# Making the scores of the next sequence inside the second feed-forward

**Profiler page.** The page is one execution under the profiler, slowest core; times in us unless marked ns, Lnnn a source line. Parts: engine busy times, 40 slices in busy tenths (PEclk is TensorE's granted clock), DMA queues, the critical chain, the costliest instruction groups (busy, mean ns, idle before and its releaser), DMA issues. The chain is left out here.

```text
span 2455.4 us, 23528 instructions
## 1 busy us (share of the span) xinstructions
PE 2015.6 (82%) x7248; PEld 961.7 (39%) x7248; DVE 1940.3 (79%) x2558; ACT 1233.4 (50%) x1763; POOL 962.8 (39%) x534
## 2 busy tenths in 40 slices
PE   5787888978788787887888878888887878968888
PEld 2353243522445234352344523444243442524424
DVE  2868968689676996769977698777977779786896
ACT  4227842277323874148631586315853168432683
POOL 3333912348032570326604175040840419304292
PEclk9999989999899998998999999999999999999999
DMA  3002000020000300003000120002100021000200
GB/s 102 1 18 54 16 19 1 18 60 9 19 1 18 69 1 19 1 17 69 1 19 1 37 50 1 19 0 58 28 1 19 1 60 26 1 19 18 52 17 18
DMA packets 36228, 58.59 MB, mean 24 GB/s; under 512 B 7200, under 2 KB 26912, under 8 KB 36064
## 3 DMA queue, kind: packets, MB, share of 16 engines
q1 hardware_dynamic: 36064, 56.60, 9.2%
HBM read 14.64 MB, written 8.39 MB: 9 GB/s over the span
## 5 line engine op out<-in xcount | busy, mean ns | idle before, releaser
L616 POOL TENSOR_TENSOR arena<-arena 128x1024 f32<-128x1024 f32 x200 | 467.9, 2361 | 284.6 <-DVE arena L1267 263.2
L601 POOL TENSOR_TENSOR arena<-arena 128x1024 f32<-128x1024 f32 x96 | 227.7, 2376 | 696.5 <-DVE arena L1068 597.0
L1267 DVE TENSOR_TENSOR_SCAN arena<-PS,arena 128x1024 f32<-128x1024 f32 x144 | 321.3, 2272 | 5.9 <-issue 4.8
L1672 PE MATMUL PS<-arena,phasesum 128*32 128x512 f32 x832 | 304.5, 633 | 0.4 <-ACT arena L845 0.4
L1416 PE MATMUL PS<-arena,headsum 128*32 128x512 f32 x672 | 191.7, 659 | 93.1 <-DVE arena L970 93.1
L649 ACT ACTIVATE h<-xs,neg_mr,rstd 128x256 f32<-128x256 f32 x192 | 99.6, 589 | 318.3 <-DVE neg_mr L954 318.3
L1399 PE MATMUL PS<-arena,wqkv 128*128 128x512 f32 x432 | 215.7, 631 | 37.0 <-ACT arena L690 27.9
L970 DVE TENSOR_TENSOR arena<-arena 128x1024 f32<-128x1024 f32 x168 | 201.4, 1246 | 3.8
L804 ACT ACTIVATE PS<-arena,theta 128x1024 int32<-128x1024 f32 x128 | 142.8, 1116 | 96.1 <-DVE arena L1207 54.7
L1366 PE MATMUL PS<-hT,w_in_q 128*128 128x512 f32 x256 | 141.7, 700 | 45.5 <-ACT arena L814 45.5
L1072 DVE TENSOR_TENSOR arena<-PS,arena 128x1024 f32<-128x1024 f32 x112 | 134.0, 1221 | 49.4 <-PE PS L1500 38.4
(11 more groups left out here) (188 smaller groups left out, 4052.8 us busy)
## 6 DMA issues: line engine op xcount, KB each, us to landing
arena<-arena SPq DMA_DIRECT2D x256, 128.0 KB, 2.4
x_in<-in_x_dram SPq DMA_DIRECT2D x9, 1024.0 KB, 5.3
out_dram<-arena SPq DMA_DIRECT2D x8, 1024.0 KB, 4.8
wqkv<-in_Wqkv_dram SPq DMA_DIRECT2D x1, 768.0 KB, 6.8
kernelof<-const_kernelof_dram SPq DMA_DIRECT2D x1, 512.0 KB, 6.2
xs<-in_W_in_q_dram SPq DMA_DIRECT2D x1, 512.0 KB, 8.0
mask<-const_mask_dram SPq DMA_DIRECT2D x1, 384.0 KB, 6.1
arena<-const_spread_dram SPq DMA_DIRECT2D x1, 384.0 KB, 6.2
```

Of the source, the lines that this page charges most:

```text
L601: pool.tensor_tensor(prods[:, u % NPROD], prods[:, u % NPROD], prods[:, (u - 1) % NPROD], ALU.add)\
L616: pool.tensor_tensor(g[:, part], g[:, part], qpT[:, q], ALU.mult).then_inc(done, 1)
L1267: dve.tensor_tensor_scan(g[:, a], flat, trig_ring[n % 3][:, a], 0.0, ALU.mult, ALU.add)\
L1672: mm = pe.matmul(PS[a:a + 32, 6 + hf], phasesum[:], num_ring[n % NNUM][:, part, HALF * hf:HALF * hf + HALF], start=(mh == 0 and part == 0) ...
```

**Old kernel.**

| what | value |
|---|---|
| median of 3 runs | 2459.07 us |
| profiled execution, its span | 2457.17 us, 2455.4 us |
| busy: TensorE, VectorE, ScalarE, GpSimd | 2015.6, 1940.3, 1233.4, 962.8 us |
| their shares of the span | 82%, 79%, 50%, 39% |
| mean granted TensorE clock | 0.939 of full speed |

**Task.**

```python
x = x + attn_a(layernorm(x))        # attn_a adds layernorm(x) itself a second time
x = x + ffn(layernorm(x))
x = x + attn_b(layernorm(x))
x = x + ffn(layernorm(x))

# attention A, 8 heads of 32: every token sees 12 offsets (0, 1, 2, 4, ... 1024)
sc = einsum('bhsd,bhskd->bhsk', qh, kg) / sqrt(d)      # the "scores"
w = softmax(where(valid, sc, -inf))
tele = einsum('bhsk,bhskd->bhsd', w, vg)               # the "values"
conv_h = depthwise causal convolution of v, 7 taps
fq, fk = elu(qh) + 1, elu(kh) + 1
low = (fq @ (fk.T @ vh)) / (fq . fk.sum + 1e-6)
out = (tele + conv_h + low) @ Wo
# attention B: prefix sums of exp(score) * cos/sin(k * theta), read out by q, silu, @ W_out ("phase")
# feed-forward
r = sigmoid((mu_r*x + (1-mu_r)*x_prev) @ W_r.T)
k = relu((mu_k*x + (1-mu_k)*x_prev) @ W_k.T) ** 2
out = r * (k @ W_v.T)
```

**Patch.** The scores of sequence n+1 are made in the second feed-forward of sequence n. GpSimd makes the products of offsets 0 to 2 at the end of `phase`; VectorE makes the other 18 between the steps of the feed-forward, and also the first softmax and two of the four elu steps. The sums take up to four offsets at once, one in each strip of 32 partitions (`SCORE_GROUPS`), so there are 6 where there were 11. The second softmax, the transposes of fk and v (`fkv_tile`), the sum of fk and v (`kv_sum`) and the two other elu steps stand at the head of `ripple` or among its values. The first sequence's scores are made ahead of the loop, and the last pass of the loop makes scores that nobody reads. The buffers that now live at once are laid out anew, and the transposed h uses banks 4 to 7 in place of 0 to 3. The diff, cut to its core:

```diff
-ELU_AT = (2, 4, 6, 8)
+NPOOL = 3
+SCORE_GROUPS = ((0, 1, 2, 3), (4, 5, 6, 7), (8, 9), (10, 11, 12, 13), (14, 15, 16, 17), (18, 19, 20))
...
+        def gate_bank(f, tp):
+            return 2 + tp % 2 if f == 1 else tp
...
+            def score(seq, u):
+                if u == 0:
+                    pool.wait_ge(qkv_sb, nth(seq, qkv_sb, 12))
+                b = PAD - OFFS[u]
+                pool.tensor_tensor(prods[:, u], qT[:, :, 0:HALF], kT[:, :, b:b + HALF], ALU.mult).then_inc(qk_pool, 1)
...
+            for u in range(NPOOL):
+                score(0, u)
             with pool.Fori(0, NSEQ) as seq:
                 ripple(seq)
                 rstd_of(seq, 1)
                 rstd0_of(seq + 1)
                 rstd_of(seq, 2)
                 phase(seq)
+                pool.wait_ge(turn_ready, nth(seq, turn_ready, NUNIT))
+                pool.wait_ge(ibc_psum, nth(seq, ibc_psum, 4))
+                score(seq + 1, 0)
+                clear_pads()
+                pool.wait_ge(pads_ready, nth(seq + 1, pads_ready, 1))
+                for u in range(1, NPOOL):
+                    score(seq + 1, u)
...
+            def exp_part(seq, e):
+                c = e % 2
+                if e == 0:
+                    act.wait_ge(xh_ready, nth(seq, xh_ready, 2))
+                src = kT[:, c, PAD:PAD + S] if e < 2 else qT[:, c]
+                act.activation((fkT if e < 2 else fqT)[:, c], src, ACT.Exp)
+            def relu_part(seq, e):
+                c = e % 2
+                src = kT[:, c, PAD:PAD + S] if e < 2 else qT[:, c]
+                if e >= 2:
+                    act.wait_ge(elu_ready, nth(seq, elu_ready, e - 1))
+                act.activation(relus[:, c], src, ACT.Relu).then_inc(exp_ready, 1)
+            def scores_out(seq, hf):
+                act.wait_ge(qk_summed, nth(seq, qk_summed, 21 if hf else 10))
+                if hf == 1:
+                    act.wait_ge(stok_psum, nth(seq, stok_psum, 1))
+                act.activation(sT, PS[:, 0], ACT.Copy).then_inc(sT_ready, 1)
...
                 middle_part(seq, 0)
-                act.wait_ge(qk_summed, nth(seq, qk_summed, 21))
-                act.activation(sT, PS[:, 0], ACT.Copy).then_inc(sT_ready, 1)
+                fkv_out(range(4))
                 evacuate_w3T(seq, 0, 0)
+                fkv_out((4, 5))
                 evacuate_w3T(seq, 0, 1)
                 softmax_exp(seq, 1)
+                fkv_out((6, 7))
+                for e in (2, 3):
+                    exp_part(seq, e)
+                    relu_part(seq, e)
...
+                if f == 1:
+                    relu_part(seq + 1, 0)
+                    relu_part(seq + 1, 1)
                 keys(1)
+                if f == 1:
+                    scores_out(seq + 1, 0)
                 gates(1)
+                if f == 1:
+                    softmax_exp(seq + 1, 0)
+                    high_part(seq + 1, 0)
+                    scores_out(seq + 1, 1)
...
+                exp_part(seq + 1, 0)
+                exp_part(seq + 1, 1)
...
+            exp_part(0, 0)
+            exp_part(0, 1)
+            relu_part(0, 0)
+            relu_part(0, 1)
+            scores_out(0, 0)
+            softmax_exp(0, 0)
+            high_part(0, 0)
+            scores_out(0, 1)
...
+            def score(seq, u):
+                hf, o = (0, u) if u < 10 else (1, u - 10)
+                a = HALF * hf
+                if u == NPOOL:
+                    dve.wait_ge(qkv_sb, nth(seq, qkv_sb, 12))
+                    dve.wait_ge(pads_ready, nth(seq, pads_ready, 1))
+                    dve.wait_ge(qk_pool, nth(seq, qk_pool, 1))
+                if u >= NPROD:
+                    dve.wait_ge(qk_summed, nth(seq, qk_summed, u - NPROD + 1))
+                b = PAD + a - OFFS[o]
+                dve.tensor_tensor(prods[:, u % NPROD], qT[:, :, a:a + HALF], kT[:, :, b:b + HALF],
+                                  ALU.mult).then_inc(qk_prod, 1)
...
-                for u in range(21):
-                    scores(u)
-                    if u in ELU_AT:
-                        elu(ELU_AT.index(u))
-                    if u == 13:
-                        soft_max(0)
-                    if u == 14:
-                        soft_norm(0)
-                    if u == 16:
-                        soft_split(0)
-                    if u == 18:
-                        low_state()
-                dve.wait_ge(qk_summed, nth(seq, qk_summed, 21))
...
-                soft_max(1)
+                soft_split(0)
+                soft_max(seq, 1)
                 for o in range(NO + 1):
                     values(0, o)
                     own_add(0, o)
                     if o == 1:
-                        soft_norm(1)
+                        soft_norm(seq, 1)
                     if o == 2:
+                        low_state()
+                        elu(seq, 2)
+                    if o == 3:
+                        elu(seq, 3)
+                    if o == 5:
                         low_z()
-                    if o == 4:
+                    if o == 6:
...
+            def last_ffn(seq):
+                def ahead(us):
+                    for u in us:
+                        score(seq + 1, u)
+                for hf in range(2):
+                    for tp in (2 * hf, 2 * hf + 1):
+                        residual(seq, 2, tp, wout_psum, WOUT_BANK[tp])
+                    moments(seq, 3, xs, hf)
+                    ahead((3 + hf,))
+                    shift_of(seq, 3, hf)
+                mix_keys(seq, 1, 0)
+                mix_gates(seq, 1, 0)
+                ahead((5, 6, 7))
+                mix_keys(seq, 1, 1)
+                mix_gates(seq, 1, 1)
+                ahead((8, 9))
+                ffn_out(seq, 1, 0)
+                ffn_out(seq, 1, 1)
+                ahead((10, 11, 12, 13, 14, 15))
+                soft_max(seq + 1, 0)
+                ahead((16, 17))
+                ffn_out(seq, 1, 2)
+                ffn_out(seq, 1, 3)
+                soft_norm(seq + 1, 0)
+                ahead((18, 19, 20))
+                elu(seq + 1, 0)
+                elu(seq + 1, 1)
...
+            for u in range(NPOOL, 16):
+                score(0, u)
+            soft_max(0, 0)
+            for u in range(16, 21):
+                score(0, u)
+            soft_norm(0, 0)
+            elu(0, 0)
+            elu(0, 1)
...
-                between(seq, 3, lambda tp: residual(seq, 2, tp, wout_psum, WOUT_BANK[tp]))
-                ffn(seq, 1)
-                for tp in range(4):
-                    ffn_out(seq, 1, tp)
+                last_ffn(seq)
...
-                        tile = pe.transpose(PS[:, 2 * hf + c, P * t:P * t + P],
+                        tile = pe.transpose(PS[:, 4 + 2 * hf + c, P * t:P * t + P],
...
+            def scores(seq, us):
+                hf = 0 if us[0] < 10 else 1
+                if us[0] == 10:
+                    pe.wait_ge(sT_ready, nth(seq, sT_ready, 1))
+                for c in range(NC):
+                    for u in us:
+                        o = u - 10 * hf
+                        j, s = o % NJ, o // NJ
+                        if c == 0 and u < NPOOL:
+                            pe.wait_ge(qk_pool, nth(seq, qk_pool, u + 1))
+                        elif c == 0:
+                            pe.wait_ge(qk_prod, nth(seq, qk_prod, u - NPOOL + 1))
+                        last_o = j + NJ * ((9 + hf - j) // NJ)
+                        mm = pe.matmul(PS[32 * j:32 * j + 32, 0], headsum[:, s, c], prods[:, u % NPROD, c],
+                                       start=(o < NJ and c == 0), stop=(o == last_o and c == NC - 1))
+                        if c == NC - 1:
+                            mm.then_inc(qk_summed, 1)
+            def scores_to_tokens(seq, hf):
+                pe.wait_ge(sT_ready, nth(seq, sT_ready, hf + 1))
+                for t in range(TH):
+                    last = pe.transpose(PS[:, 1 - hf, P * t:P * t + P], sT[:, P * t:P * t + P], ident[:])
+                last.then_inc(stok_psum, 1)
...
-                    if u >= 2:
+                    if u < 2:
+                        pe.wait_ge(fkv_ready, nth(seq, fkv_ready, 6 + 2 * u))
+                    else:
                         pe.wait_ge(wv_prod, nth(seq, wv_prod, u - 1))
...
-                for p in range(5):
-                    scores((2 * p, 2 * p + 1))
-                scores_to_tokens(0)
+                tap(0, 0)
+                scores_to_tokens(seq, 1)
                 for t in range(4):
                     fkv_tile(t)
-                for p in range(5):
-                    scores((10 + 2 * p, 11 + 2 * p))
-                    if p == 0:
-                        for t in range(4, T):
-                            fkv_tile(t)
-                    if p == 2:
-                        kv_sum()
-                scores((20,))
                 weights_to_channels(0, (0, 1))
-                scores_to_tokens(1)
```

(160 more changed lines are left out.)

82 lines of the change are left out of this document (16 added, 66 removed).

**Estimate beforehand.** The prediction took VectorE and TensorE to wait on each other in opposite stages, feed-forward and scores, which interleaving would overlap. It summed 2459 - 112 + 20 = 2367 us and predicted 2368 us, between 2332 and 2415 us.

**After the run.** The edit saved 2.6% of the run time.

The change made the kernel faster: 2393.38 us in the median against 2457.07 us, a ratio of 0.974 (95% interval 0.9726 to 0.9755). The prediction was 2368 us, between 2332 and 2415 us, so the time lies in the range, with 64 us gained where about 90 were forecast. The profiled execution of after is the quickest of its four, 2387.66 us, with a span of 2385.5 us.

The account below looks back on a forecast made before the run.

Parts of the forecast that it names:

- The stretch from the first residual to the first values: Second feed-forward plus next sequence's scores on VectorE: 82.5 us falls to 62 us, 20 less, once the stages overlap.
- the wait for the first spread weight: In that stretch, transposes of fk and v must empty their banks before the first spread weight: 7 us.
- the other waits: In that stretch, in-order waits between VectorE and TensorE: some 5 us.
- TensorE's sums: Score sums on TensorE: 24 us a sequence in 11 passes, taken as 13 in 6 passes of four offsets.
- GpSimd makes three products off the path: After attention B's last product, GpSimd pays 7 us off the path; VectorE loses 3.6 us of products.
- The values pay 4 us for what moved into them: Values stage, held by TensorE, gains the state's sums and the moved steps: 4 us charged a sequence.
- The last pass's idle scores: Last loop pass computes scores for nobody, putting its feed-forward off by about 15 us.
- the values of the sequence without a gain: The values' 4 us, added to the last pass's delay for some 20 us, in part hidden by the store.
- The gain is 16 us in each of seven periods: Per sequence, the stretch's 20 us less the values' 4 us leaves 16; seven passes gain 112 us.
- The way to a slower kernel: Feed-forward steps queue behind score sums in both in-order engines, stretch stays near 82 us: about 2505 us; slower, chance 0.04.

**Why the prediction was right in direction and range, and where its sum missed.**

The main cause of the gain is the order: each in-order engine has score work of the next sequence between the steps of the feed-forward, where it used to wait. With the order alone undone, and buffers, banks, four-offset sums and GpSimd's products kept, the kernel took 2474.9 us, slower than the 2455.6 us of the kernel before beside it; with the order it takes 2393.4 us. The interleaving is worth 81.5 us, more than the whole gain of 64.

- *The stretch from the first residual to the first values shrinks from 82.5 to 62 us: 50 of work, 7 of waiting while the transposes of fk and v empty their banks, 5 of other waits.* The total is right, 60.5 us, and so is the work: VectorE's fell from 57.2 to 49.9 us, its idle time from 25.3 to 10.6. How the idle time divides was wrong, and that two misses cancelled is luck: the wait for the first spread weight, which stands behind those transposes, was 1.58 us in place of 7, and the other waits were 9.0 us in place of 5. The longest of them, 4.12 us, is for ScalarE's first step on the softmax weights at the head of attention A, which began 2.20 us after ScalarE had copied the last scores. Not all of the shorter stretch is the order: with the scores behind the feed-forward it took 70.8 us, since three products and some steps had left it.
- *TensorE's sums cost 24 us a sequence in 11 passes and 13 in 6, and the change saves the difference.* Wrong in what makes a sum short, and too low: the changed kernel's sums take 154.3 us for nine sets of scores (eight, and one that nobody reads), 17.1 us a set. With two offsets a call in place of four neither this (153.4 us) nor the time (2394.6 us) moved: two calls on different strips took 1.94 us, one call of four 1.92. With sums of four in the kernel before, at the old place, TensorE was busy with them for 198.8 us in place of 191.7, and the kernel was slower by 44 us, most of it because the sum of the linear state came later in that run. So the grouping did not make the sums of the kernel before long. What fits the runs is that they take long where TensorE waits for VectorE's products: it idled 93.1 us ahead of them in the kernel before, and with the sums of four put behind the feed-forward, where the products again come one after the other, they took 185.3 us.
- *GpSimd makes three products off the path.* Wrong, and the largest miss that one run settles. With one product on GpSimd and the other two on VectorE the kernel took 2371.0 us, 22.4 less. VectorE's last pair of steps in attention B took 4.73 us beside GpSimd's two products, 1.47 before, and 1.42 with them gone. All 32 of these steps, two pairs in each sequence, took 21.4 us before, 54.4 us in the changed kernel and 27.7 us in that run: 3.3 us a sequence came back. The Trainium skill, SBUF — State Buffer, section Who interferes with whom, says that a VectorE instruction with two SBUF inputs contends with a GpSimd instruction that reads SBUF, and that of two such instructions the later one is blocked until the earlier ends. The trace agrees: the pair has both inputs in SBUF, and its 4.73 us end 0.5 us after GpSimd's products.
- *The values pay 4 us for what moved into them.* Mis-sized: 8.3 us, 7.6 of them in the first half. The two elu steps are 2.3 us of it, by the run that shortened them (2374.7 us). The rest is read from the trace alone. The linear state moved in, and one 128x32 step of it took 2.13 us beside a GpSimd sum of products where it took 0.24 before (all 16 steps of that line 18.9 us in place of 3.8); against this, a later step that had taken 1.96 us before took 0.56. And VectorE has two new waits for a spread weight of TensorE. In the one of 2.07 us the sum of fk and v, which starts when the last banks of the transposes are emptied, stands ahead of the weight in TensorE's order; in the one of 1.86 us the z sums do, the denominators of the linear part, which start when the second elu step ends. TensorE had idled for 5.56 us ahead of the z sums, and its granted clock over them was 0.50 of full speed, which is 1.2 GHz: they took 1.94 us, where they took 1.07 in the kernel before at the full 2.4 GHz.
- *The last pass's idle scores cost 15 us, and with 4 us for the values of the sequence without a gain it is some 20.* The sum is right, 19.2 us, its parts are not: the end took 10.8 us more, and the first residual came 8.4 us later. That they make up for each other is luck.
- *The gain is 16 us in each of seven periods.* The trace has 12.7, so the gains add up to 89 us where the sum had 112. In the sequence that was cut into stages it was 12.0: the stretch itself did 2 us better than forecast, and the values' 4.3 us and 1.8 us in the rest of the sequence took it back. In that rest VectorE's work grew by 4.1 us, which is what the steps beside GpSimd's products took more, and its idle time fell by 2.3.
- *The way to a slower kernel, 2505 us (its parts add up to 2506): the steps of the feed-forward queue behind the score sums.* It did not come: the first residual to the last output of the feed-forward took 37 us before and 43 after, but the scores were nearly done by then.

What stays open: the two waits in the values and the held step of the linear state were not removed in a run, so their 4 us and 2 us are a reading of the trace, and so is the lower clock's part of the second wait. How much a truly longer sum would cost in the interleaved place was not measured either, as the split calls took no longer.

**What to carry to other kernels.**

Where two neighbouring stages wait on opposite engines and the second needs nothing of the first, put the steps of one between those of the other in every engine's order; here the same work in the same buffers took 2474.9 us one behind the other and 2393.4 us interleaved. Price what has to move out of the way (the steps pushed into the next stage, the first and the last pass) in the stage that receives it. Before handing an elementwise product to GpSimd, look at what VectorE runs at that moment: a long VectorE instruction with no idle time ahead of it can be a wait.

**What the runs showed of the hardware.**

VectorE and GpSimd held each other up in both directions. VectorE's pair of steps with two SBUF inputs went from 1.47 to 4.73 us beside GpSimd's products; and GpSimd's first step of the LayerNorm's scale, 128x4 elements, went from 0.20 to 1.09 us where it began inside a VectorE product, as these lines of after show (VectorE, then GpSimd):

```profile
1188.48 1.19 DVE L1018 TENSOR_TENSOR arena<-arena 128x1024 f32<-128x1024 f32 x1
```

```profile
1188.64 1.09 POOL L594 TENSOR_TENSOR veps<-mv,eps 128x4 f32<-128x4 f32 x1 [3.74 <-DVE mv L975]
```

The product ends at 1189.67 and the GpSimd step at 1189.73. With the scores put behind the feed-forward no VectorE product ran at that moment, and the 48 such steps of GpSimd took 9.6 us, where they took 23.8 in the changed kernel.

Sums into different strips of 32 partitions run beside each other across separate calls: 16 instructions took 1.94 us as two calls of two offsets and 1.92 us as one call of four, and one call of two offsets alone, 8 instructions, took 1.91 us. The granted clock was 1.00 of full speed in all three.
